# Gathers of a recommendation tower in twelve groups of three a slab, each behind a milestone of TensorE, instead of two runs of eighteen

## The diff under test

Gathers of a tile are issued in six groups of three. For the even tile the first group waits as before; the following ones wait for 4 and 8 banks of pair products, for the end of the odd transposes, and for 12 and 16 banks of pair products, all of the slab before. The odd tile's groups wait for 2, 4, 6 and 8 hot lookups and for the second and fourth bank of even transposes of the same slab; this holds in the first slab too, while the even tile of the first slab waits for its ids alone. Number and size of the gathers and all other engines' work are as before.

```diff
--- before.py
+++ after.py
@@ -85,6 +85,8 @@
 GRAM_FILLS = SLAB_TILES * GRAM_TILE_FILLS
 MLP_FILLS = HIDDEN1 // 128 + HIDDEN2 // 128 + 1
 HOT_BUFFERS = 2
+PACE = 3
+PACE_GROUPS = GATHERED // PACE
 HALF = ROW_CHUNKS // 2
 IDS_AT_A_TIME = ONE_HOT // 2
 H1_BUFFERS = 2
@@ -362,18 +364,40 @@
 
         @block.gpsimd
         def _(pool):
-            def gather_tile(slab, h):
-                pool.wait_ge(idx_loaded[h], total(slab, 16, 16))
-                if not is_first(slab):
-
-                    pool.wait_ge(lookup_filled, total(later(slab, -1), LOOKUP_FILLS, tile_fill(h + 1, 0)))
-
-                pool.nop(nofuse=True)
-                for n, f in enumerate(GATHER_TABLES):
+            def gather_group(slab, h, group):
+
+                for n in range(group * PACE, min((group + 1) * PACE, GATHERED)):
+                    f = GATHER_TABLES[n]
                     nc.gpsimd.indirect_dma_start(
                         rows[h][:, (1 + n) * EMBED:(2 + n) * EMBED], None, tables[f],
                         bass.IndirectOffsetOnAxis(idx[h][:, f:f + 1], axis=0)).then_inc(
                         first_gathered[h] if n < FIRST_GATHERS else rest_gathered[h], 16)
+
+            def gather_even_tile(slab):
+
+                pool.wait_ge(idx_loaded[0], total(slab, 16, 16))
+                for group in range(PACE_GROUPS):
+                    if not is_first(slab):
+
+                        before = later(slab, -1)
+                        if group == 0:
+                            pool.wait_ge(lookup_filled, total(before, LOOKUP_FILLS, tile_fill(1, 0)))
+                        elif group == 3:
+                            pool.wait_ge(lookup_filled, total(before, LOOKUP_FILLS, LOOKUP_FILLS))
+                        else:
+                            pool.wait_ge(gram_filled, total(before, GRAM_FILLS, (0, 4, 8, 0, 12, 16)[group]))
+                    pool.nop(nofuse=True)
+                    gather_group(slab, 0, group)
+
+            def gather_odd_tile(slab):
+
+                pool.wait_ge(idx_loaded[1], total(slab, 16, 16))
+                for group in range(PACE_GROUPS):
+
+                    fills = 2 * (group + 1) if group < 4 else tile_fill(0, 2 * (group - 4) + 2)
+                    pool.wait_ge(lookup_filled, total(slab, LOOKUP_FILLS, fills))
+                    pool.nop(nofuse=True)
+                    gather_group(slab, 1, group)
 
             nc.gpsimd.iota(first_row[:, :], pattern=[[1, 1]], base=0, channel_multiplier=ROW_CHUNKS,
                            allow_small_or_imprecise_dtypes=True).then_inc(first_row_made, 1)
@@ -381,11 +405,11 @@
             pool.wait_ge(ident_zeroed, 1)
             nc.gpsimd.affine_select(out=ident[:, :], in_=ident[:, :], compare_op=ALU.not_equal, fill=1.0,
                                     base=0, pattern=[[-1, 128]], channel_multiplier=1).then_inc(ident_made, 1)
-            for h in range(SLAB_TILES):
-                gather_tile(FIRST, h)
+            gather_even_tile(FIRST)
+            gather_odd_tile(FIRST)
             with pool.Fori(0, SLABS - 1) as i:
-                for h in range(SLAB_TILES):
-                    gather_tile((i, 1), h)
+                gather_even_tile((i, 1))
+                gather_odd_tile((i, 1))
 
         @block.scalar
         def _(act):
```

## What the kernel has to compute

```python
e = jnp.stack([tbl_0[ids[:, 0]], tbl_1[ids[:, 1]], ..., tbl_25[ids[:, 25]]], axis=1)
combined = jnp.concatenate([dense_features[:, None, :], e], axis=1)      # 2048 x 27 x 128
interactions = jnp.einsum('bfd,bgd->bfg', combined, combined)
iu, ju = jnp.triu_indices(27, k=1)
z = jnp.concatenate([dense_features, interactions[:, iu, ju]], axis=1)
h = jnp.concatenate([z, r_dense_features], axis=1)                        # 2048 x 607
h = jnp.maximum(h @ W_top1 + b_top1, 0.0)                                 # 512
h = jnp.maximum(h @ W_top2 + b_top2, 0.0)                                 # 256
y = h @ W_top3
```

## Baseline

| | |
|---|---|
| time, median of 3 | 429.96 us (429.84 to 431.49) |
| profiled execution: span (no other time of it is recorded) | 660.2 us, 8614 instructions |
| TensorE busy, matmuls | 429.5 us (65%) |
| GpSimd busy | 281.6 us (43%) |
| VectorE busy | 235.2 us (36%) |
| ScalarE busy | 221.2 us (34%) |
| mean granted clock of TensorE | 0.782 |
| gathers (software queue) | 9216 packets, 18.89 MB |
| all DMA | 43.25 MB, 66 GB/s over the span |

### Profiler output for the unedited kernel

The page is one execution under the profiler, slowest core; times in us unless marked ns, Lnnn a source line. Parts: engine busy times, 40 slices in busy tenths (PEclk is TensorE's granted clock), DMA queues, the critical chain, the costliest instruction groups (busy, mean ns, idle before and its releaser), DMA issues.

```text
span 660.2 us, 8614 instructions
## 1 busy us (share of the span) xinstructions
PE 429.5 (65%) x2992; PEld 401.6 (61%) x2992; DVE 235.2 (36%) x725; ACT 221.2 (34%) x291; POOL 281.6 (43%) x295
## 2 busy tenths in 40 slices
PE   0346617595657947389354974759745796657997
PEld 0335617495646946389253973749735696556987
DVE  2236603273204702066030750307411273204533
ACT  0214413242323515045131441524423243323662
POOL 6771456407371273703746045550546307371000
PEclk9966967697766967689775896859958597577998
DMA  4754112241142411224221331413214131122020
GB/s 119 201 164 122 33 44 76 49 85 52 35 82 59 71 52 39 72 69 55 54 63 44 79 51 44 68 40 88 51 36 78 46 84 49 33 82 61 23 45 23
DMA packets 53496, 43.25 MB, mean 66 GB/s; under 512 B 33706, under 2 KB 47266, under 8 KB 53481
## 3 DMA queue, kind: packets, MB, share of 16 engines
q1 hardware_dynamic: 44264, 24.16, 17.4%
q0 software_dynamic: 9216, 18.89, 10.7%
HBM read 37.27 MB, written 5.76 MB: 65 GB/s over the span
## 4 chain that ended last, share of the span: by engine, by line
PE 55%; issue 16%; another core or an unknown queue 13%; SPq 5%; DMA 4%; ACT 4%; DVE 3%; DVEq 0%
PE lookup L661 21%; PE gram L699 15%; PE lookup L681 6%; DMA stage<-tbl 3%; ACT stage L423 3%; PE mlp L722 3%; PE mlp L723 3%; PE mlp L724 3%; SPq L288 3%; PE mlp L793 2%; DVE hot L524 1%; DVE emb L257 1%; SPq L283 1%; SPq L342 0%
## 5 line engine op out<-in xcount | busy, mean ns | idle before, releaser
L373 POOL DMA_INDIRECT rows<-tbl,idx x288 | 280.8, 975 | 315.8 <-PE lookup L681 154.1
L423 ACT COPY stage<-gram 108x416 f32<-108x416 f32 x128 | 107.1, 879 | 260.6 <-remote 207.4
L661 PE MATMUL lookup<-hot,table_high 125*128 125x256 f32 x512 | 149.7, 324 | 63.9 <-issue 39.7
L699 PE MATMUL gram<-emb 128*108 128x104 f32 x1024 | 124.5, 281 | 83.2 <-ACT stage L423 51.0
L699 PEld LDWEIGHTS gram<-emb 128*108 128x108 f32 x1024 | 114.1, 192 | 91.7 <-ACT stage L423 55.6
L524 DVE TENSOR_SCALAR hot<-hot_ids_h 128x256 fp32r<-128x256 f16 x512 | 115.2, 292 | 137.6 <-remote 72.3
L661 PEld LDWEIGHTS lookup<-hot,table_high 125*128 125x128 f32 x512 | 115.7, 226 | 72.6 <-issue 70.8
L661 PE MATMUL lookup<-hot,table_low 125*128 125x256 f32 x512 | 145.6, 316 | 17.6 <-issue 17.5
L661 PEld LDWEIGHTS lookup<-hot,table_low 125*128 125x128 f32 x512 | 115.8, 226 | 17.5 <-issue 17.5
L257 DVE COPY emb<-lookup 128x512 f32<-128x512 f32 (+1 forms) x48 | 52.5, 1109 | 177.0 <-PE lookup L681 93.0
L681 PE MATMUL lookup<-ident,rows 128*128 128x128 f32 x304 | 53.9, 315 | 41.1 <-issue 25.8
(11 more groups left out here) (72 smaller groups left out, 309.1 us busy)
## 6 DMA issues: line engine op xcount, KB each, us to landing
hot_ids_i<-hot_ids SPq DMA_DIRECT2D x16, 512.0 KB
pair_products<-stage SPq DMA_DIRECT2D x28, 175.5 KB
rows<-tbl,idx POOLq DMA_INDIRECT x288
stage<-tbl SPq DMA_DIRECT2D x8, 500.0 KB
inter<-pair_products SPq DMA_DIRECT2D x16, 117.0 KB
rows<-dense SPq DMA_DIRECT2D x16, 64.0 KB
inter<-pair_products SPq DMA_DIRECT2D x8, 104.0 KB
stage<-w_inter SPq DMA_DIRECT2D x1, 702.0 KB
```

The lines of the kernel that those rows point to most:

```text
L373: nc.gpsimd.indirect_dma_start(rows[h][:, (1 + n) * EMBED:(2 + n) * EMBED], None, tables[f], bass.IndirectOffsetOnAxis(idx[h][:, f:f + 1], ...
L423: nc.scalar.copy(dst, src).then_inc(gram_emptied, 1)
L661: last = nc.tensor.matmul(lookup[t % LOOKUP_BANKS][:, 0:SLAB], part[t][:, k * EMBED:(k + 1) * EMBED], hot[t % HOT_BUFFERS][0:ROW_PARTS, k, :],
L699: last = nc.tensor.matmul(gram[fill % GRAM_BANKS][0:BLOCK, i * BLOCK_COLS:(i + 1) * BLOCK_COLS], four.rearrange("p j f -> p (j f)"), four[ ...
```

## A guess before measuring

GpSimd was taken to bound the kernel about as tightly as TensorE: seven slabs at 45 to 46 us, 75 to 85 us of start and 28 us of tail make about 430; net +5 gives 435 us, range 428 to 441.

## On the chip

Change in run time: +1.9%.

The change makes the kernel slower: 438.98 us (433.63 to 439.48, 4 runs) against 429.95 us (429.84 to 431.49, 4 runs). The ratio is 1.0187 with a 95% interval of 1.0116 to 1.0258, so 5.0 to 11.1 us, 9.0 us by the medians.

The account below looks back on a forecast made before the run.

Parts of the forecast that it names:

- GpSimd's slab: GpSimd's 36 gathers of a slab, 975 ns each plus 0.30 us of issue between two: about 46 us, whatever their order.
- The size of the delay: Nine odd gathers of slab 0, 11.5 us, stand behind the last hot lookup; GpSimd reaches slab 1 about 8 us later.
- The milestones of the later slabs: Waits before gather groups in the steady state: GpSimd, where already behind TensorE, finds them passed; the spacing does nothing.
- TensorE's slab: TensorE's unstalled work for one slab, hot lookups, pair products and the rest: 44 to 45 us.
- the 10 us allowed for the perceptron, transposes and evacuations: In TensorE's time for a slab, the estimate for the rest and its evacuations: some 10 us.
- The direction: Whole kernel: slower by over 0.5% at chance 0.60, within 0.5% at 0.23, faster by over 0.5% at 0.17.
- Relief at the start: At the start, some 0.6 MB fewer compete with the table loads, whose wait lasts 23 us: 0 to 4 us back.
- The sum: Whole kernel: 5 to 8 us lost at the end against 0 to 4 us back, net +5 us.
- the late gathers: GpSimd reaches slab 1 about 8 us later without slack to win it back: 5 to 8 us at the end.

## Review

### Why the prediction was right

**The main cause.** GpSimd issues the gathers without a pause from the second slab to the end, before and after the change, at 1.29 us each, 46.5 us for the 36 of a slab; TensorE, where it never waits for gathered rows (the kernel before with 32 gathers a slab), needs 41.4 us a slab. GpSimd therefore sets the end, and whatever delays its first gather of the second slab delays the end. The change delays it: that gather came at 68.5 us in the kernel before and at 78.7 us after, and the last one at 392.7 and 402.8 us. With the waits of the odd tile taken away in the first slab alone, the changed kernel was back at 431.7 us (before 430.6); with these six waits alone added to the kernel before, it took 435.5 us.

**GpSimd's slab: right.** The prediction added 0.975 us of work and 0.30 us between two gathers to 46 us a slab, whatever their order. Measured are 1.291 us a gather, 46.5 us a slab, after the change, and 1.292 before.

**The size of the delay: right.** The prediction said that nine gathers of the first slab's odd tile, 11.5 us, would stand behind the last hot lookup (TensorE's lookups in the tables kept on the chip), near 67 us. The trace has the first of the nine at 67.2 us and the first gather of the second slab at 78.7 us, 11.5 us later. Set against kernels without the waits this is 8 to 10 us (70.5 us in the changed kernel without the first slab's waits, 68.5 us in the kernel before); the prediction had 8. The pauses before 67 us cost nothing by themselves: in the kernel before GpSimd stands still until 68.5 us as well, when the even transposes free the buffer.

**The milestones of the later slabs: right.** They were forecast to be found passed and to do nothing. No gap between two gathers after 78.7 us is longer than 0.31 us, and with seven slabs paced and the first not, the ratio to the kernel before is 1.0028 (0.9987 to 1.0068). As long as GpSimd is behind, no effect of the spacing can be told from none.

**TensorE's slab: mis-sized.** The prediction put TensorE at 44 to 45 us a slab, nearly level with GpSimd, and left open which of the two sets the pace. With 32 gathers a slab TensorE ran unhindered at 41.4 us. The term too large was the 10 us allowed for the perceptron, transposes and evacuations: with the other terms at 34.5 us (16 for the hot lookups, 6.3 up to the first pair products, 12.2 for the pair products of two tiles), about 7 are left for it. So GpSimd had not 1 to 2 us more than TensorE but 5. The direction did not hang on that size: it was enough that GpSimd is the slower of the two. The same error spoiled the expectation that 32 gathers a slab would give GpSimd time to catch up; it took 28, where the changed kernel came to 398.7 us and its loss was all but gone.

**Relief at the start: 0 to 4 us forecast, about 1 us seen at most.** By the prediction fewer gathers would compete with the table loads. But TensorE began the second slab's lookups at 87.6 us after the change, 86.9 us with the first slab's waits taken away, and 85.0 us in the kernel before. The two long waits for tables on the chain were 21.3 and 21.7 us after the change, and 21.3 and 22.9 us without the first slab's waits. The start is not made shorter.

**The sum.** 5 us more than before were forecast (5 to 8 for the late gathers, less 0 to 4 of relief); measured are 9.0 more, 5.0 to 11.1. Between two profiles, the changed kernel with and without the first slab's waits, the difference is 9.1 us (437.6 and 428.5). Of these, 6.8 are the later last gather (402.8 against 396.0), within the 5 to 8; little or no relief is to be taken off. The other 2.3 us lie between the last gather and the end, 34.8 us against 32.5, for which the forecast had no term. Most of that, 1.8 us, is the stretch from the last pair products on, which took 29.8 us with TensorE at half clock in its first part and 28.0 us with full clock there. The unchanged kernel in its one profile ended still sooner (31.8 us behind its last gather), but that run, 426.3 us, was shorter than all the others of this kernel. How the 9 us of the medians divide in the runs that were not profiled stays open.

**What a gather costs GpSimd.** Each gather occupies the engine for 0.99 us and is followed by 0.30 us, 36 times a slab, which makes it the bound of this kernel; it lands 2.5 us after its issue in the median. The Trainium skill, "DMA: Bandwidth & Descriptors", section "Anatomy of one DMA — SWDGE (gpsimd) path", fits a DMA issued by GpSimd as 2.0 us and bytes / 436e3, by which I estimate 2.15 us for the 64 KB of a gather; the 2.5 us of the trace are near it. The same section of the Trainium skill calls the time for generating descriptors small and variable; what part of the 0.99 us goes into that no run here shows, but the whole of it is not small beside 41.4 us of TensorE.

### What to carry to other kernels

When one engine issues transfers without a pause and takes longer for a period than the engine that it feeds, its rate times their number is a bound, and a later start of that run comes out at its end: here by 10.1 us at the first gather of the second slab and by 10.1 us at the last gather, between the profiles of the kernel before and after. Waits put in front of such an engine in the first period, where without them it had run ahead, are paid at the end even if all later waits find their milestone passed. So before pacing an engine, count its work for a period against the period: here 46.5 against TensorE's 41.4 us. The number of gathers weighed far more than their order: leaving out four of 36 a slab, at the price of rows that are not looked up, took 33.5 us off the kernel before.

### What the runs showed of the hardware

TensorE's clock in the last slab differs from run to run. In both kernels TensorE stands still some 7.5 us for the last gathers (7.46 us after the change, 7.70 in the kernel before), and the granted clock falls from full speed (2.4 GHz) to half (1.2). Windows of five microseconds, with the granted clock after the engines' busy times, the kernel after the change and then the kernel before:

```profile
395.00:400.00 5.00, 0.05 (x1) 0.00 (x0) 0.00 (x0) 0.94 (x2) 3.78 (x5) 0.78 0.46 92
400.00:405.00 5.00, 2.49 (x12) 2.49 (x13) 1.17 (x1) 0.49 (x1) 2.85 (x4) 0.50 0.41 86
405.00:410.00 5.00, 4.00 (x21) 3.58 (x20) 2.08 (x2) 2.21 (x3) 0.00 (x0) 0.50 0.00 0
410.00:415.00 5.00, 5.00 (x47) 5.00 (x47) 0.00 (x0) 4.29 (x6) 0.00 (x0) 0.86 0.01 3
```

```profile
385.00:390.00 5.00, 0.00 (x0) 0.00 (x0) 0.00 (x0) 0.00 (x0) 3.77 (x4) 0.81 0.63 118
390.00:395.00 5.00, 3.39 (x16) 3.27 (x16) 1.71 (x2) 1.17 (x1) 2.82 (x3) 0.50 0.26 60
395.00:400.00 5.00, 3.99 (x39) 3.58 (x38) 1.55 (x2) 3.40 (x4) 0.00 (x0) 1.00 0.02 3
```

After the change TensorE worked on from 402.5 us and was at half speed until after 410; in the kernel before it worked on from 391.6 us and was at full speed from 395. What that costs can be read from the stretch from the first of the last pair products to the end, which holds the same work in every run. The changed kernel, and the changed kernel without the waits of the first slab:

```profile
407.83:437.60 29.77, 25.83 (x212) 25.26 (x212) 7.98 (x23) 11.77 (x21) 0.00 (x0) 0.94 0.13 26
```

```profile
400.52:428.50 27.98, 24.05 (x212) 23.55 (x212) 8.01 (x23) 11.57 (x21) 0.00 (x0) 0.98 0.14 27
```

The seven profiles after the stretched one fall into two groups. The stretch took 29.8 to 30.1 us in three, with a granted clock of 0.51 to 0.64 in its first 5 us (the changed kernel, the kernel before with the waits of the first slab, the changed kernel with 32 gathers), and 27.8 to 28.0 us in the other four, with 1.00 there. So the half clock costs some 2 us here. The three are also those in which the delay from the first slab reaches the end; why the clock came back later in them was not tried. Single runs of the change spread over 6 us (433.63 to 439.48), for which this is a candidate that is not shown.

With 28 gathers a slab, six gathers issued after a pause took far longer than 0.95 us, 3.0 to 5.3 us: 5.21 us at 304.34 and 5.22 us at 345.70 in the rows above, while VectorE was making one-hot matrices (48 operations without a break from 339.49 to 349.90 us). Gathers without a pause before them took 1.02 us beside the same work (at 340.39 and 343.11 us). Why was not tried.
